# Four graph layers on one core: adjacency scatters dealt anew, hops without identity products, the table of places made later

**Profiler page.** The page is one execution under the profiler, slowest core; times in us unless marked ns, Lnnn a source line. Parts: engine busy times, 40 slices in busy tenths (PEclk is TensorE's granted clock), DMA queues, the critical chain, the costliest instruction groups (busy, mean ns, idle before and its releaser), DMA issues. The chain is left out here.

```text
span 9322.0 us, 154655 instructions
## 1 busy us (share of the span) xinstructions
PE 6856.3 (74%) x40368; PEld 5219.1 (56%) x40368; DVE 4823.1 (52%) x17110; ACT 3116.6 (33%) x8262; POOL 4362.6 (47%) x4441
## 2 busy tenths in 40 slices
PE   5447777699261999999999947777457777577775
PEld 5146777577240565656565635555445555277775
DVE  5557777566455333333332256666655555644444
ACT  1024444588120000000000036666366665033332
POOL 1667777577664000000000037777277775077775
PEclk9656566799675999999999965555555555765565
DMA  3568888333000455555555522222222222311113
GB/s 106 90 170 280 279 281 267 96 87 87 16 1 14 173 183 183 180 180 186 180 181 179 186 44 53 51 52 52 40 50 53 53 52 42 119 48 52 52 52 49
DMA packets 584742, 1048.03 MB, mean 112 GB/s; under 512 B 168420, under 2 KB 413524, under 8 KB 549074
## 3 DMA queue, kind: packets, MB, share of 16 engines
q1 hardware_dynamic: 397602, 742.43, 24.5%
q0 software_dynamic: 155168, 284.37, 12.4%
q10 hardware_dynamic: 31248, 13.00, 0.8%
HBM read 851.64 MB, written 187.79 MB: 112 GB/s over the span
## 5 line engine op out<-in xcount | busy, mean ns | idle before, releaser
L1803 PE MATMUL ps_o<-hop_parts,hop_adj 128*128 128x384 bf16 x12985 | 2161.2, 327 | 238.0 <-DVEq L1838 238.0
L1803 PEld LDWEIGHTS ps_o<-hop_parts,hop_adj 128*128 128x128 bf16 x12985 | 1273.2, 98 | 1086.6 <-DVEq L1838 226.3
L1001 POOL TENSOR_TENSOR ln_l_rstd<-ln_l_var,minus_half 128x50 f32<-128x50 f32 x4 | 33.5, 8366 | 2611.9 <-DVE ln_l_var L986 2611.9
L2003 POOL DMA_INDIRECT g2p_got<-table_g,src_idx x832 | 825.5, 992 | 440.7 <-issue 217.4
L1451 POOL DMA_INDIRECT r_got<-table_r,rel_idx x832 | 817.0, 982 | 440.2 <-issue 225.1
L2003 POOL DMA_INDIRECT g1p_got<-table_g,src_idx x832 | 802.4, 964 | 385.9 <-issue 210.6
L1055 POOL DMA_INDIRECT a_got<-table_vq,src_idx x832 | 811.3, 975 | 336.2 <-issue 238.9
L725 POOL DMA_INDIRECT adj_dram<-t_val,t_idx x782 | 827.0, 1057 | 283.8 <-issue 254.5
L948 ACT COPY g1w_t<-ps_t 128x512 f32<-128x512 f32 x5 | 2.9, 585 | 2617.7 <-PE ps_t L932 2617.7
L1842 DVE TENSOR_REDUCE hop_total<-ps_o 128x128 f32<-128x384 f32 x265 | 147.6, 557 | 1212.9 <-PE ps_o L1813 1087.3
L2146 DVE TENSOR_TENSOR gat_sums<-gat_sums,ps_o 128x132 f32 (+1 forms) x1560 | 453.7, 291 | 481.5 <-issue 338.1
(11 more groups left out here) (507 smaller groups left out, 13861.1 us busy)
## 6 DMA issues: line engine op xcount, KB each, us to landing
hop_adj<-adj_dram SPq DMA_DIRECT2D x265, 1568.0 KB, 6.8
adj_dram<-zeros SPq DMA_DIRECT2D x53, 1568.0 KB
acc<-key_dram SPq DMA_DIRECT2D x208, 256.0 KB
rows_dram<-a_got SPq DMA_DIRECT2D x208, 256.0 KB, 4.2
v_rows<-rows_dram SPq DMA_DIRECT2D x208, 256.0 KB
table_r<-rel_o SPq DMA_DIRECT2D x50, 512.0 KB, 2.6
a_got<-table_vq,src_idx POOLq DMA_INDIRECT x832
g1p_got<-table_g,src_idx POOLq DMA_INDIRECT x832
```

The source lines that it names most:

```text
L1803: last = pe.matmul(bank(at), adj[slot][:, s * P:(s + 1) * P], rows(hop, s), start=(s == 0), stop=(s == TILES - 1 and extra))
L2003: pool.indirect_dma_start(got[:, j % STEPS, u, :], None, table, bass.IndirectOffsetOnAxis(ap=m.src_idx[:, c:c + 1], axis=0)).then_inc(s_ga ...
```

**Starting point.**

- median of 3 runs: 9328.39 us (9323.86 to 9331.53)
- the profiled execution: 9323.53 us, span 9322.0 us
- TensorE busy, of the span: 6856.3 us (74%)
- VectorE busy: 4823.1 us (52%)
- GpSimd busy: 4362.6 us (47%)
- mean granted TensorE clock: 0.72
- adjacency products (L1803), recorded: 12985, busy 2161.2 us

**Reference program.**

```python
def _L0_gnn_ref(x, edge_index, edge_attr, ...):
    ...
    attn = ex / den[dst]
    wv = v[src] * attn[:, :, None]
    out = jax.ops.segment_sum(wv, dst, num_segments=N)
    out = out.reshape(N, HID) @ oW + ob
    x = layer_norm(x + out, ln1_g, ln1_b)
    h = x @ f1W + f1b
    h = jax.nn.gelu(layer_norm(h, lnf_g, lnf_b), approximate=False)
    h = h @ f2W + f2b
    return layer_norm(x + h, ln2_g, ln2_b)

def _L1_gnn_ref(x, edge_index):
    # self-loops added, norm = D^-1/2 A D^-1/2
    h = x
    for _ in range(5):
        agg = jax.ops.segment_sum(norm * h[row], col, num_segments=n)
        h = (1.0 - 0.8) * agg + 0.8 * x
    return h

x = _layernorm(x + _L0_gnn_ref(x, ...), axis=-1)
x = _layernorm(x + _L1_gnn_ref(x, edge_index), axis=-1)
x = _layernorm(x + _L2_gnn_ref(x, ...), axis=-1)
x = _layernorm(x + _L3_gnn_ref(x, ...), axis=-1)
```

**Patch.** The scatters are dealt in other numbers: 494 (before 540) in the value pass, 24 (28) in the output projection, 17 (15) in each of ten rounds of the feed-forward block. A norm now takes two numbers, the scatters ahead of its root and those behind it: 16 and 14 in ln1 (before 16 behind), 16 and 14 in ln2 (before 24 behind), 18 and all that are left in ln_l0 (before all that were left). The identity product of each tile's row is gone; VectorE instead sums the three parts of the node's own row before it waits for the product, scales them, and adds them where it scaled the sum. `last_of_round` comes after the first splitting of the node rows instead of ahead of it.

```diff
-def layer_norm(nc, sem, m, tag, rows, gain=None, shift=None, add=None, scatter=0):
+def layer_norm(nc, sem, m, tag, rows, gain=None, shift=None, add=None, scatter=(0, 0)):
...
             def _(pool):
+                scatter_edges(m, pool, scatter[0])
                 pool.wait_ge(s_var, 1)
                 pool.tensor_tensor(rstd[:, :], var[:, :], m.minus_half[:, 0:var.shape[1]], ALU.pow).then_inc(s_rstd, 1)
-                scatter_edges(m, pool, scatter)
+                scatter_edges(m, pool, scatter[1])
...
-                    scatter_edges(m, pool, 15)
+                    scatter_edges(m, pool, 17)
...
-    value_pass(nc, sem, m, "v0", H0, 540)
+    value_pass(nc, sem, m, "v0", H0, 494)
...
-    project_rows(nc, sem, m, "oproj", normalised, m.w_o[:, :], residual, scatter=28)
-    layer_norm(nc, sem, m, "ln1", m.own[:, :, :], m.g_ln1[:, :], m.b_ln1[:, :], scatter=16)
+    project_rows(nc, sem, m, "oproj", normalised, m.w_o[:, :], residual, scatter=24)
+    layer_norm(nc, sem, m, "ln1", m.own[:, :, :], m.g_ln1[:, :], m.b_ln1[:, :], scatter=(16, 14))
     feed_forward(nc, sem, m, m.own, m.own)
-    layer_norm(nc, sem, m, "ln2", m.own[:, :, :], m.g_ln2[:, :], m.b_ln2[:, :], scatter=24)
-    layer_norm(nc, sem, m, "ln_l0", m.X[:, :, :], add=m.own[:, :, :], scatter=SCH)
+    layer_norm(nc, sem, m, "ln2", m.own[:, :, :], m.g_ln2[:, :], m.b_ln2[:, :], scatter=(16, 14))
+    layer_norm(nc, sem, m, "ln_l0", m.X[:, :, :], add=m.own[:, :, :], scatter=(18, SCH))
...
                     blocks(at, i, hop, False)
-                    pe.matmul(bank(at), m.ident_h[:, :], rows(hop, t), start=False, stop=False)
                     pe.wait_ge(s_hot, i * BODY + (hop * TILES + b + 1))
...
+                    h, s, own, at = total[:, 0:1, :], total[:, 1:2, :], total[:, 2:3, :], bass.ds(t, 1)
+                    dve.tensor_reduce(own, parts[hop % 2][:, at, :, :].rearrange("p t k d -> p t d k"), AX, ALU.add)
+                    dve.drain()
+                    dve.tensor_scalar(own, own, (out_gain if hop == HOPS - 1 else sum_gain)[:, at], None, ALU.mult)
                     summed(hop * VT + XT + b, i)
-                    h, s, at = total[:, 0:1, :], total[:, 1:2, :], bass.ds(t, 1)
...
-                        dve.tensor_scalar(s, h, out_gain[:, at], None, ALU.mult)
+                        dve.scalar_tensor_tensor(s, h, out_gain[:, at], own, ALU.mult, ALU.add)
...
-                    dve.tensor_scalar(s, h, sum_gain[:, at], None, ALU.mult)
+                    dve.scalar_tensor_tensor(s, h, sum_gain[:, at], own, ALU.mult, ALU.add)
...
                 dve.tensor_copy(m.ident_h[:, :], m.ident[:, :])
-                last_of_round(dve, m)
...
                     split(0, n * LOT, LOT, total[:, :, :], rest[:, :, :])
+                last_of_round(dve, m)
+                dve.drain()
                 for hop in range(HOPS):
```

**Effect.** Change in run time: -1.2%.

The kernel takes 9215.58 us (median of 4 runs, 9209.38 to 9221.23) where the kernel before takes 9327.82 us (4 runs): a ratio of 0.9881 (95% interval 0.9866 to 0.9896), 112 us less. 9221 us were predicted, in a range of 9204 to 9244. The profiled execution took 9209.38 us, with a span of 9207.9 us.

The account below looks back on a forecast made before the run. GpSimd's scatters and waits mostly bound the stages before the hops, VectorE's table the hops' start, TensorE the hops. Dealing 60, table 7.5 and hops 40 sum to 107 us saved, so 9221 us, range 9204 to 9244.

Parts of the forecast that it names:

- the dealing: Stages from value pass to ln_l0: dealing the scatters anew brings about 60 us in all.
- The value pass, 58 us expected: Value pass: GpSimd ends last; 46 fewer scatters at 1.27 us take off 58 us, GpSimd still ending some 12 us behind VectorE.
- The scatters fit where GpSimd waited; elsewhere nearly even: Norms and feed-forward: moved scatters fill GpSimd's waits; ln1 +5, feed-forward +4, ln2 -5, ln_l0 -3 us.
- late roots: Norms: sixteen scatters ahead of a root take 20.4 us, so each root comes some 4 to 7 us late.
- The projection, 2 or 3 us expected: Output projection: gains 2 or 3 us.
- The table, 7.5 us expected: Before the hops: VectorE's table, made while TensorE waits, moves under the first adjacency row and brings 7.5 us.
- The hops, 40 us expected: Five hops: TensorE is the limit at 0.165 us a product; dropping 245 products brings 40 us.
- room for about 1 us more per tile: Hops: VectorE, busy 169.32 of 468 us, can do about 1 us more per tile ahead of its wait.
- The strongest rival: Hops: strided bf16 sum takes 6 us, VectorE paces at 9.6 us a tile, about 190 us more; slower given 0.02.

**Why the prediction was right.**

The kernel became 112 us faster, and the forecast was 107. The main cause, shown by runs, is that GpSimd issues the adjacency scatters where it had waited for VectorE: with the new dealing alone the kernel took 9259.3 us instead of 9327.5, 68 us less. The other 42 us came with the hops without identity products and the later table, which alone took 9285.5 us. That the total came within 5 us of the forecast is in part luck: in the traces the dealing brought about 70 us instead of 60 and the hops 36 instead of 40, misses of opposite sign.

*The value pass, 58 us expected.* The step was that GpSimd ends last there and one scatter costs 1.27 us, so that 46 fewer take off 58 us. The mechanism held; the stage became 63.1 us shorter. From the first scatter to the end of the last there were about 59 us less; the other 4 lie between the last scatter and the next stage, 7.55 us before and 3.78 us after. That gap was not in the sum, and why it shrank is not shown; it was 3.78 us in all kernels with 494 scatters there.

*The scatters fit where GpSimd waited; elsewhere nearly even.* The step was that sixteen scatters ahead of a norm's root, and two more in each feed-forward round, fill GpSimd's waits for VectorE at the price of late roots. The forecast gave +5 us for ln1, +4 for the feed-forward block, -5 for ln2, -3 for ln_l0, and the traces gave +3.9, +4.6, -6.4 and -3.3. Two experiments show that this step carries the gain. With only the number in the value pass lowered to 494, so that the 46 scatters ended up behind the last norm's root, the kernel took 9325.3 us: nothing was gained. With the new dealing but all scatters of the norms behind their roots it took 9304.2 us, 44.8 us more than with some ahead; the 23 us that were left go with GpSimd's waits ahead of the roots in the feed-forward block, 25.5 us there and 47.7 in the kernel before. The roots did come late, by about 6 us each, inside the 4 to 7 us of the forecast.

*The projection, 2 or 3 us expected.* This term was sized too small: it gave 5.5 us, and 5.0 us in the kernel with the new dealing alone. With 28 scatters GpSimd ended 2.8 us behind VectorE, and the next stage began 2.95 us later still; with 24 it ends ahead of VectorE, and the next stage begins 1.34 us after VectorE's last instruction. What an engine that comes last adds to the meeting at a stage's end was left out, as in the value pass.

*The table, 7.5 us expected.* Right: the stretch from the end of the last norm to the first row's products shrank by 7.9 us, and VectorE still waited 1.30 us for that row with the table done.

*The hops, 40 us expected.* The mechanism is exact in the pace. The step was that TensorE's stream sets the pace of the hops at 0.165 us a product, so that 245 products fewer save 40 us. A tile was 54 products (49 adjacency products, the identity product and 4 for repeated edges) and took 8.775 us, and is 53 products and takes 8.613 us: 0.1625 us a product either way, at a granted clock of 1.00, the 2.4 GHz level. The Trainium skill, in "TensorE: Matmul & The Clock Gate", section "Wait — 56ns, not 53.3ns?", has back-to-back products start N / 2.4 GHz + about 2.5 ns apart; for 384 columns that is an estimate of 162.5 ns, and the trace agrees. VectorE's extra sum of 0.55 us costs nothing on the path. The forecast saw room for about 1 us more per tile on VectorE, and on average it is there: after the change VectorE still waits about 2.8 us in most tiles of the first four hops and 5.0 in the last. In nine of the 245 tiles it does not wait at all and comes 1.0 to 2.2 us late, but TensorE's stream runs on: in the 8 us around the first hop's first such tile it is busy all 8.

The pace gives 245 x 0.1625 = 39.8 us; the hops became 35.8 us shorter. The missing 4 us lie at the four changes from one hop to the next, where VectorE must split the last tile before TensorE can go on: from the last sum of one hop to the first of the next took 11.3 us twice and 12.7 us twice before, and 12.8 to 13.3 us in all four after. That is mostly TensorE's clock after the pause, told below: it fell at two of the four changes before and at all four after, and two falls at 1.4 us each make 2.8 of the 4 us. Whether the change makes it fall more often stays open. With the hops changed alone it fell at all four too (12.7 to 13.4 us), but three kernels that kept the identity product and changed only the dealing showed 12.6 to 14.2 us at eleven of their twelve changes. The amount is small: code that did not change differs as much between the two executions (+3.5 us up to the value pass, -4.0 us behind the hops).

*The strongest rival*, that the sum over strided bf16 parts takes some 6 us and VectorE then paces the hops, did not come: it takes 0.55 us, as the same shape in f32 from PSUM does (0.56).

**What to carry to other kernels.**

Where an engine has a fixed amount of background work and ends several stages last, count its waits over all these stages: moving work between them is worth just what it fills of those waits, and a shorter tail in one stage alone is worth nothing (494 instead of 540 in the value pass: 9325.3 against 9327.5 us). Putting background work ahead of a step that others wait for can pay although it makes that step late: with roots 6 us later in three norms the kernel was still 44.8 us faster than with all of it behind them. A stream that one engine paces can be costed by its products to the nanosecond; its pauses, and the meetings of engines at the ends of stages, need terms of their own.

**What the runs showed of the hardware that was not expected.**

**TensorE's clock after a short pause.** Busy time and granted clock by windows at a change of hop: in the kernel before at the second change and at the third, then in the kernel after at the second.

```profile
core 0: us, PE busy (x) PEld busy (x) DVE busy (x) ACT busy (x) POOL busy (x), PEclk, DMA share, GB/s
3977.80:3980.90 3.10, 0.01 (x1) 0.02 (x2) 2.41 (x8) 0.00 (x0) 0.00 (x0) 1.00 0.67 190
3980.90:3984.90 4.00, 4.00 (x25) 2.44 (x26) 1.03 (x3) 0.00 (x0) 0.00 (x0) 1.00 0.61 254
...
4451.00:4455.00 4.00, 4.00 (x18) 2.07 (x17) 0.79 (x2) 0.00 (x0) 0.00 (x0) 0.68 0.50 213
```
```profile
3890.60:3893.70 3.10, 0.00 (x1) 0.01 (x1) 2.43 (x8) 0.00 (x0) 0.00 (x0) 1.00 0.72 202
3893.70:3897.70 4.00, 4.00 (x15) 1.97 (x16) 1.03 (x3) 0.00 (x0) 0.00 (x0) 0.57 0.58 245
3897.70:3901.70 4.00, 4.00 (x26) 2.41 (x25) 0.00 (x0) 0.00 (x0) 0.00 (x0) 1.00 0.00 0
```

TensorE pauses for just over 3 us at each change. Once it goes on at a clock of 1.00, with 25 products in 4 us; at other changes the mean clock of those 4 us is 0.68 or 0.57, most of it at the 1.2 GHz level, with 18 or 15 products recorded, and it is back at 1.00 in the next 4 us. The loss is about 1.4 us a change. At two changes of the kernel with only the value pass's number lowered to 494, the clock stayed at the 1.2 GHz level for about 6 us, and the change took 14.1 and 14.2 us instead of 11.3.

**GpSimd held by VectorE.** The timelines of VectorE and of GpSimd in ln1 of the kernel after, at the gain and the shift:

```profile
2498.32 6.82 DVE L994 TENSOR_TENSOR own<-own,g_ln 128x6400 f32<-128x6400 f32 x1
2505.21 6.83 DVE L996 TENSOR_TENSOR own<-own,b_ln 128x6400 f32<-128x6400 f32 x1
```
```profile
2497.61 0.97 POOL L725 DMA_INDIRECT adj_dram<-t_val,t_idx  x1 [0.30 <-issue]
2498.88 7.10 POOL L725 DMA_INDIRECT adj_dram<-t_val,t_idx  x1 [0.30 <-issue]
2506.29 6.59 POOL L725 DMA_INDIRECT adj_dram<-t_val,t_idx  x1 [0.30 <-issue]
```

A scatter of 0.97 us takes 7.10 or 6.59 us beside a long elementwise operation with both inputs in SBUF. The Trainium skill, in "SBUF — State Buffer", section "Who interferes with whom", says that a VectorE instruction with two SBUF inputs contends with a GpSimd instruction that reads SBUF; the trace agrees. Both kernels pay this once at the end of the value pass (8.2 to 8.4 us), twice in ln1 and twice in ln2, and the change adds one such scatter (7.05 us) beside the first addition of ln_l0, so it explains none of the gain; no kernel was run that moves the scatters off these operations.
